# Four expert tiles beside the last three tower rounds of a two-layer audio model

## The chip, the cores and the metric

The kernel is one program on one core of a Trainium2 chip. The metric is the device time of one execution in microseconds. Engines: PE (TensorE, with PEld for its weight loads), DVE (VectorE), ACT (ScalarE), POOL (GpSimd) and SP (SyncE, which here only issues transfers). Each engine works off its own instructions in the order in which they are written; they meet by semaphores.

## The reference

The input is (64, 256, 192) in float32. Layer 0: pairs of steps are pooled by a softmax, which leaves 64 x 128 = 8192 tokens of 192 channels; then a recurrent attention (a scan over 128 steps) and an MLP of 768 hidden units, each behind a layer norm and with a residual. Layer 1: attention of 12 heads, whose softmax runs over the queries, and a mixture of experts:

```
logits = flat @ router_w.T                      # 8 experts
top_w, top_i = top_k(softmax(logits), 2); top_w /= top_w.sum()
out += w_e * (gelu(flat @ w1[e] + b1[e]) @ w2[e] + b2[e])   # for each expert e, of its tokens
```

So 16,384 pairs of token and expert are to be computed, each with two matrices of 192 x 768.

## The kernel before

**Tower.** The 64 sequences go in 16 groups of four (`NG` = 16, numbered 0 to 15; 512 tokens each). A round runs the stages of several groups side by side (`stages`): the first stage (pooling and recurrent attention), the MLP, the attention of layer 1, and routing. The order of the stages' steps on each engine is written out by hand in that engine's `round_`. The loop over rounds ends with rounds in which ever fewer stages have a group: in the three rounds that begin with `r_places(12)`, `(13)` and `(14)` the first stage has none.

Attention takes a group in four tiles of 128 queries and each in two halves: `c_scores` (PE) writes four banks, `c_max` (DVE) reads them, `c_exps` (ACT) writes the probabilities, `c_values` scales (DVE) and multiplies (PE), `c_project` and `c_attn_add` finish. The next tile's scores wait for the exps of this one, since they use the same banks.

**Routing.** `r_pick` finds the two best experts (DVE), `r_places` counts with matmuls (PE), `r_place` turns counts into row numbers (DVE), and `r_scatter` writes each token's normalised row twice to a table in DRAM, `expert_rows_in`, which has a region for each expert (POOL, eight indirect DMAs a group). When the last but one group is counted, `pad_rows` knows where a region can end, and SP writes two blocks of 512 empty rows there for each expert (16 stores, L477). When all groups are counted, DVE works out a table of tiles (L1647 to L1711): which expert and which rows each tile has. SP waits for the table, for the last scatter and for the last store of the tower's output before it loads anything for the experts.

**Expert stage.** There are 32 full tiles of 512 rows (`NF`) and 7 that are half as long. Weights are split into a high and a low part, and so are rows and hidden values, so that several passes of a fast matmul give the precision of float32: `e_transposes` (8 transposes), `e_up` (6 blocks of 5 matmuls of 512 columns, four banks), `e_gelu` (ACT, twice per block, once rounded to the high part), `e_low` (DVE), `e_down` (4 blocks of 12 matmuls, four banks), `e_result` (DVE) and `e_add` (POOL, four indirect DMAs that add to the output in DRAM). POOL makes the low part of w1, ACT its high part, DVE both of w2. Loads run one to four tiles ahead.

The buffers of the expert stage lie where those of the tower were. The change touches `rounds`, the end of SP's, PE's, ACT's, POOL's and DVE's programs for the tower, `r_places`, `r_place` and the table.

Of the kernel before, what the change touches and what calls it, by code (L numbers as in the profile page):

```python
# [5 lines left out]
ALU = mybir.AluOpType  # L6
# [39 lines left out]
def build_tower(nc, a, out):  # L46
# [16 lines left out]
    NF, EH = NB * T * 2 // ET, ET // 2  # L63
# [15 lines left out]
    with ExitStack() as ctx:  # L79
# [25 lines left out]
        w_tok = sg("w_tok", [P, KC, C])  # L105
        w_k = sg("w_k", [P, KC, C])
        w_v = sg("w_v", [P, KC, C])
        w_r = sg("w_r", [P, KC, C])
        w_o = sg("w_o", [P, KC, C])
        chan = sg("chan", [P, 5, KC])  # L110
        decay = sg("decay", [P, KC * G, T])
# [16 lines left out]
        hA = sg("hA", [P, G, C])  # L128
        hA_kept = sg("hA_kept", [P, G, C])
        hnA = sg("hnA", [P, G, C])  # L130
# [4 lines left out]
        hTA = sg("hTA", [P, KC * G, T + 1])  # L135
        tanh_r = sg("tanh_r", [P, KC * N])
        o_s = sg("o_s", [P, 1 + KC * N])
        p_s = sg("p_s", [P, 1 + KC * N])
        q_s = sg("q_s", [P, 1 + KC * N])
        sy = sg("sy", [P, KC * N])  # L140

        buf = [sg(f"wkv{n}", [P, KC * N]) for n in range(6)]

        def flat(n):
            return buf[n][:, :]

        def steps(n):
            return buf[n][:, :].rearrange("p (s t) -> p s t", t=T)

        diff, z_s = steps(0), flat(0)  # L150
        xr, keep = flat(1), steps(1)
        xk, take = flat(2), flat(2)
        xv, take_v = flat(3), flat(3)
        dT = flat(4)
        tanh_d = buf[5][:, 0:G * C].rearrange("p (t c) -> p t c", c=C)

        k_s = sg("k_s", [P, KC * N])
        v_c = sg("v_c", [P, KC * N])
# [62 lines left out]
        mth = buf[0][:, 0:E * MAXT].rearrange("p (e m) -> p e m", m=MAXT)  # L221
# [3 lines left out]
        over = buf[1][:, 0:E * MAXT].rearrange("p (e m) -> p e m", m=MAXT)  # L225
        over_half = buf[2][:, 0:E * MAXT].rearrange("p (e m) -> p e m", m=MAXT)
# [21 lines left out]
        ok_f = sg("ok_f", [P, NT])  # L248

# [3 lines left out]
        def ring(depth, name, shape, dt=F32):  # L253
# [34 lines left out]
            b1_in b1_psum b1_ready b1_stored  # L288
            w_high w_low w2_split e_xT_psum x_high x_low e_up_psum e_hid e_hid_low e_down_psum
# [32 lines left out]
        def rounds(engine, round_):  # L322

            for i in range(-1, 5):
                round_(i)
            with engine.Fori(5, NG - 1) as i:
                round_(i)
            for i in range(NG - 1, NG + 4):  # L330
                round_(i)
# [39 lines left out]
        def added(t, d):  # L371
# [5 lines left out]
            return 16 * (ES * min(j, NF) + ES // 2 * max(j - NF, 0))  # L377

# [10 lines left out]
        def _(sp):  # L389
# [73 lines left out]
            store_h(NG - 4)  # L463
# [1372 lines left out]
```

## Time and profile before

| what | us |
|---|---|
| median of 3 runs (lowest, highest) | 1876.86 (1875.06, 1876.97) |
| profiled execution | 1862.02 |
| its span | 1859.1 |
| PE, DVE, ACT, POOL busy | 1608.5, 1451.9, 1199.9, 746.2 |
| mean granted clock of TensorE | 0.924 |

The span runs from the first instruction to the last. Busy time is an average over stages with different limits; the rows below take single stretches. A granted clock of 1 is the upper of TensorE's two levels, 2.4 GHz, and 0.5 is the lower, 1.2 GHz; a value between is a mean over time.

### The profile page before, as it was taken

The numbers are of one execution on the slowest core, as the hardware profiler recorded it, in microseconds if no ns is written. First come the engines' busy times: TensorE is split into PE (matmuls) and PEld (weight loads), VectorE is DVE, ScalarE is ACT, GpSimd is POOL, SyncE is SP. The second block draws the span as 40 slices with busy tenths as digits, with TensorE's granted clock in tenths as the row PEclk, the third lists the DMA queues.
The fourth block names the chain that finished last, engine by engine and source line by source line (L and its number), as shares of the span: only waits on it lengthen the run. The fifth ranks groups of instructions, "written<-read, shape, count | busy, mean of one in ns | idle before, by whom it ended". The sixth has DMA issues, their size and how long they took to land.

```text
span 1859.1 us, 32863 instructions
## 1 busy us (share of the span) xinstructions
PE 1608.5 (87%) x10537; PEld 1219.4 (66%) x10537; DVE 1451.9 (78%) x2783; ACT 1199.9 (65%) x3205; POOL 746.2 (40%) x743
## 2 busy tenths in 40 slices
PE   4467999989989989989989889762999999999986
PEld 2244666656666656656656566552899999999976
DVE  5676888888788888788788863333899898998996
ACT  2135778777677777777777766652766666666643
POOL 0001132332332341342342330313477776777765
PEclk8689999999999999999999988755999999999987
DMA  4000010110110110110110100164476776766662
GB/s 115 26 26 18 18 50 27 42 49 25 40 49 25 40 49 25 40 49 25 40 49 9 41 24 10 44 216 142 125 175 156 161 172 162 174 155 163 168 150 55
DMA packets 121801, 145.36 MB, mean 78 GB/s; under 512 B 21009, under 2 KB 100354, under 8 KB 121730
## 3 DMA queue, kind: packets, MB, share of 16 engines
q1 hardware_dynamic: 92368, 113.00, 20.1%
q0 software_dynamic: 26592, 29.92, 8.6%
q10 hardware_dynamic: 2770, 1.56, 0.3%
q8 instruction: 37, 0.61, 0.1%
q14 instruction: 34, 0.28, 0.0%
HBM read 92.74 MB, written 46.77 MB: 75 GB/s over the span
## 4 chain that ended last, share of the span: by engine, by line
PE 68%; DVE 14%; ACT 8%; issue 5%; POOL 3%; DMA 1%; SPq 0%; DVEq 0%; POOLq 0%; ACTq 0%
PE ps L884 12%; PE ps L897 9%; PE ps L666 7%; PE ps L551 5%; PE ps L741 5%; PE ps L899 4%; PE ps L538 3%; PE ps L653 3%; PE ps L555 3%; PE ps L757 3%; PE ps L770 3%; PE ps L699 2%; ACT probs L1038 2%; PE ps L687 2%; PE ps L658 2%
## 5 line engine op out<-in xcount | busy, mean ns | idle before, releaser
L1277 POOL DMA_INDIRECT out<-ey,etoken x142 | 252.2, 1776 | 146.1 <-DVE ey L1775 57.0
L1038 ACT ACTIVATE probs<-ps,nmax 128x128 f32<-128x128 f32 x768 | 270.9, 387 | 39.4 <-DVE nmax L1500 39.4
L897 PE MATMUL ps<-w_hl,h_hi 128*128 128x384 f32 x852 | 256.1, 370 | 11.9 <-DVE ey L1775 11.9
L1150 ACT ACTIVATE h_full<-ps,eb 128x512 f32<-128x512 f32 (+1 forms) x234 | 158.4, 677 | 152.8 <-PE ps L884 152.6
L899 PE MATMUL ps<-w_hl,h_lo 128*128 128x192 f32 x852 | 217.0, 255 | 0.0
L1500 DVE TENSOR_REDUCE nmax<-ps 128x6 f32<-128x768 f32 x128 | 121.2, 950 | 105.4 <-PE ps L741 104.0
L1038 ACT ACTIVATION_READ_ACCUMULATOR probs<-ps,nmax 128x1 f32 x768 | 174.4, 227 | 0.0
L897 PEld LDWEIGHTS ps<-w_hl,h_hi 128*128 128x128 f32 x852 | 165.0, 194 | 13.0 <-issue 11.4
L1267 POOL TENSOR_TENSOR w_lo<-w_raw,w_hi 128x1536 fp32r<-128x1536 f32 x39 | 156.4, 4011 | 40.3 <-ACT w_hi L1130 40.3
L899 PEld LDWEIGHTS ps<-w_hl,h_lo 128*128 128x128 f32 x852 | 167.6, 197 | 0.0
L1151 ACT ACTIVATE h_hi<-ps,eb 128x512 fp32r<-128x512 f32 (+1 forms) x234 | 159.6, 682 | 0.0
L1245 POOL DMA_INDIRECT expert_rows_in<-rowR,slot_i x128 | 139.6, 1091 | 47.6 <-issue 45.6
L1735 DVE TENSOR_TENSOR h_lo<-h_full,h_hi 128x512 fp32r<-128x512 f32 (+1 forms) x234 | 143.9, 668 | 15.5 <-ACT h_hi L1151 14.7
L884 PE MATMUL ps<-x_hl,w_hi 128*128 128x512 f32 (+1 forms) x468 | 139.9, 381 | 8.8 <-DVE x_hl L1742 8.5
L741 PE MATMUL ps<-qT,kT 32*128 32x128 f32 x1536 | 128.7, 309 | 17.7 <-ACT qT L1032 12.3
L1201 POOL TENSOR_SCALAR shiftR<-mvR 128x4 f32<-128x4 f32 x16 | 26.8, 1675 | 291.6 <-DVE mvR L1534 291.6
L741 PEld LDWEIGHTS ps<-qT,kT 32*128 32x128 f32 x1536 | 103.8, 205 | 55.4 <-issue 38.3
L884 PE MATMUL ps<-x_hl,w_lo 128*128 128x512 f32 (+1 forms) x468 | 137.3, 375 | 0.0
L666 PE MATMUL ps<-w_down,hid 128*128 128x192 f32 x768 | 135.6, 330 | 1.4 <-ACT hid L1018 1.4
L653 PE MATMUL ps<-hTB,w_up 128*128 128x512 f32 x192 | 104.9, 660 | 30.4 <-ACT hid L1018 19.2
L666 PEld LDWEIGHTS ps<-w_down,hid 128*128 128x128 f32 x768 | 123.6, 190 | 5.8 <-ACT hid L1018 2.2
L1201 POOL TENSOR_SCALAR shiftC<-mvC 128x4 f32<-128x4 f32 x16 | 3.9, 241 | 283.0 <-DVE mvC L1351 283.0
(274 smaller groups left out, 3847.7 us busy)
## 6 DMA issues: line engine op xcount, KB each, us to landing
w_raw<-in_L_ffn_w SPq DMA_DIRECT2D x39, 576.0 KB, 4.8
ex<-expert_rows_in SPq DMA_DIRECT2D x32, 528.0 KB, 5.3
w_raw<-in_L_ffn_w SPq DMA_DIRECT2D x39, 384.0 KB, 4.9
w_raw<-in_L_ffn_w SPq DMA_DIRECT2D x78, 192.0 KB, 5.5
xt<-in_x SPq DMA_DIRECT2D x16, 768.0 KB, 4.6
expert_rows_in<-xt SPq DMA_DIRECT2D x17, 528.0 KB, 6.8
hA_kept<-hA SPq DMA_DIRECT2D x16, 384.0 KB
out<-resC SPq DMA_DIRECT2D x16, 384.0 KB, 2.6
```

The source lines that it names most:

```text
L653: nc.tensor.matmul(ps[:, 2 + m % 2, :], w_up[:, m % 2, m * P:(m + 1) * P], hTB[:, m % 2, :], start=True, stop=False)
L666: last = nc.tensor.matmul(ps[:, 2 + t // 2, (t % 2) * C:(t % 2 + 1) * C], hid[:, m, t * T:(t + 1) * T], w_down[:, m, :], start=(m == 0), s ...
L741: last = nc.tensor.matmul(ps[:, 4 + j, heads], kT[rows, t, heads], qT[rows, t % 2, heads], start=True, stop=True)
L884: last = nc.tensor.matmul(ps[:, m % 4, 0:n_rows], w, x, start=(n == 0), stop=(n == len(terms) - 1))
L897: nc.tensor.matmul(ps[:, 4 + s, 0:2 * C], h_hi[b][:, m, q], w2_hl[b][:, m, :], start=(m == 0), stop=False)
L899: last = nc.tensor.matmul(ps[:, 4 + s, 0:C], h_lo[b][:, m, q], w2_hl[b][:, m, 0:C], start=False, stop=(m == FM - 1))
L1038: last = nc.scalar.activation(probs[:, t % 2, HJ * c + j, :], ps[:, 4 + j, c * P:(c + 1) * P], ACT.Exp, bias=nmax[:, t, j, c:c + 1], accum ...
L1150: nc.scalar.activation(h_full[:, m, 0:n], ps[:, m % 4, 0:n], ACT.Gelu, bias=eb1[u][:, m:m + 1])
L1151: nc.scalar.activation(h_hi[b][:, m, 0:n], ps[:, m % 4, 0:n], ACT.Gelu, bias=eb1[u][:, m:m + 1]).then_inc(S["e_hid"], 1)
L1267: nc.gpsimd.tensor_tensor(w1_lo[b][:, :, :], w1_raw[b][:, :, :], w1_hi[b][:, :, :].bitcast(F32), ALU.subtract).then_inc(S["w_low"], 1)
L1277: nc.gpsimd.indirect_dma_start(total, bass.IndirectOffsetOnAxis(ap=etoken[u][:, s:s + 1], axis=0), ey[b][:, s, :], None, bounds_check=NB * ...
L1735: nc.vector.tensor_tensor(h_lo[b][:, m, 0:n], h_full[:, m, 0:n], h_hi[b][:, m, 0:n].bitcast(F32), ALU.subtract).then_inc(S["e_hid_low"], 1)
```

## The change

`NK` = 4 full tiles leave the expert stage (`NF` is 28) and are computed as "front tiles" 0 to 3 while the last three tower rounds run. They take rows of the first `FG` = 12 groups, whose counts are known in `r_place(12)`: 18 short DVE instructions (`front_counts`, `front_table`) give each front tile its expert and first row. The last rounds, which were further turns of `round_`, are now written out as one list per engine, `last_rounds`, in which the front tiles' steps stand between those of the tower. A front tile has one set of buffers, in the place of the first stage's (free when the last `hB` is made), and two banks, 0 and 1, for its transposes, its six up blocks and its four down blocks in turn. DVE makes both parts of w1 and of w2. The final table takes the front tiles off the counts and moves the first rows on. The expert stage's loads wait until the front tiles' results are added.

```
-    NF, EH = NB * T * 2 // ET, ET // 2
+    NK, FG = 4, NG - 4
+    NF, EH = NB * T * 2 // ET - NK, ET // 2
...
+            def front_loads(f):
+                if f == 0:
+                    sp.wait_ge(S["f_table"], 1)
+                    sp.wait_ge(S["b1_stored"], 16)
+                    sp.wait_ge(S["scattered"], 16 * 2 * G * FG)
+                    sp.wait_ge(S["hB_ready"], NG)
+                else:
+                    sp.wait_ge(S["f_w2"], f)
...
+                sp.dma_start(f_w1_raw[:, 0, :], ...).then_inc(S["f_in"], 16)
+                for half in range(2):
+                    sp.dma_start(f_w1_raw[half * CL:(half + 1) * CL, 1, :], ...).then_inc(S["f_in"], 16)
+                if f > 0:
+                    sp.wait_ge(S["f_added"], 16 * ES * f)
...
+                sp.dma_start(f_x[:, :, :], rows_in[bass.ds(at, ET), :]...).then_inc(S["f_in"], 16)
+                sp.dma_start(f_b1[:, :], ...)
+                sp.dma_start(f_b2[:, :], ...)
+                sp.dma_start(f_w2_raw[:, :, :], ...)
+            front_loads(0)
             store_h(NG - 3)
+            front_loads(1)
             store_h(NG - 2)
...
             sp.wait_ge(S["pads_ready"], 1)
             for e in range(E):
...
+            front_loads(2)
             store_h(NG - 1)
+            front_loads(3)
...
+            sp.wait_ge(S["f_added"], 16 * ES * NK)
             expert_steps(sp, e_step, 0)
```

PE's new steps, and where the front tiles stand in its list (each step of the tower is as before; `...` are steps of the tower):

```
+            def f_transposes(f):
+                pe.wait_ge(S["f_in"], front_in(f))
+                if f == 0:
+                    pe.wait_ge(S["hB_ready"], NG)
+                else:
+                    pe.wait_ge(S["f_y"], ES * f)
...
+            def f_up(f, m):
+                if m == 0:
+                    pe.wait_ge(S["f_x_low"], f + 1)
+                    pe.wait_ge(S["f_w1"], f + 1)
+                if m >= 2:
+                    pe.wait_ge(S["f_hid"], FM * f + m - 1)
...
+            def f_down(f, s):
+                if s == 0:
+                    pe.wait_ge(S["f_hid"], FM * f + FM)
+                    pe.wait_ge(S["f_hid_low"], FM * f + FM)
+                    pe.wait_ge(S["f_w2"], f + 1)
+                if s >= 2:
+                    pe.wait_ge(S["f_y"], ES * f + s - 1)
...
+                c_queries(NG - 3, 3, NG - 2)
+                f_transposes(0)
+                c_values(NG - 3, 1, NG - 2)
...
+                c_queries(NG - 2, 3, NG - 1)
+                f_transposes(1)
+                c_values(NG - 2, 1, NG - 1)
...
+                c_values(NG - 1, 0, None)
+                c_scores(NG - 1, 2, 0)
+                f_transposes(2)
+                c_scores(NG - 1, 2, 1)
+                c_queries(NG - 1, 3, None)
+                f_up(2, 0)
...
+                c_values(NG - 1, 1, None)
+                c_scores(NG - 1, 3, 0)
+                c_project(NG - 1, 0)
+                f_down(2, 0)
+                f_down(2, 1)
+                c_scores(NG - 1, 3, 1)
+                f_down(2, 2)
+                f_down(2, 3)
...
+                c_project(NG - 1, 3)
+                r_transposes(NG - 1, None)
+                f_transposes(3)
+                r_logits(NG - 1)
+                f_up(3, 0)
+                r_places(NG - 1)
+                f_up(3, 1)
...
```

Between the first two of these, `f_up(0, ...)` and the first three `f_down(0, ...)` stand ahead of `c_queries(14, 0)`, and `f_up(1, ...)` and `f_down(1, ...)` between `c_transposes(15)` and `c_queries(15, 0)`. `f_transposes`, `f_weights1` and `f_pick` wait until all seven transfers of a front tile are there (`front_in`); `f_up` computes a block in 5 matmuls into bank `m % 2`, `f_down` one in 12 matmuls into bank `s % 2`. On DVE:

```
+                c_values(NG - 2, 1)
+                f_weights1(1)
+                f_pick(1)
+                c_max(NG - 2, 3, 0)
...
+                c_max(NG - 1, 1, 1)
+                c_values(NG - 1, 0)
+                f_weights1(2)
+                c_max(NG - 1, 2, 0)
+                f_pick(2)
+                f_rows(2)
+                f_weights2(2)
+                f_low(2, (0,))
+                f_low(2, (1,))
+                c_max(NG - 1, 2, 1)
...
+                c_attn_add(NG - 1, 3)
+                f_weights1(3)
+                f_pick(3)
+                f_rows(3)
+                r_pick(NG - 1)
+                r_place(NG - 1)
+                f_weights2(3)
...
```

and on POOL:

```
+                r_scatter(NG - 3)
+                f_add(0)
+                rstd(NG - 1, "c", ...)
...
+                f_add(1)
+                r_scatter(NG - 2)
+                f_add(2)
+                rstd(NG - 1, "r", ...)
...
+                r_scatter(NG - 1)
+                f_add(3)
```

ACT has `f_gelu(2, (0, 1))`, `(2, 3)` and `(4, 5)` between the exps of the third tile's first and second half of group 15.

## Rows read from the trace of the kernel before

**Rows 1.** Timeline of PE, experts: start, us, engine, line, count [idle before].
```profile
1297.00 1.22 PE L884 MATMUL ps<-x_hl,w_hi 128*128 128x512 f32 x2 [2.64 <-DVE x_hl L1742]
...
1318.05 1.03 PE L865 MATMUL ps<-ident,ex 128*128 128x128 f32 x8
...
1739.13 1.03 PE L865 MATMUL ps<-ident,ex 128*128 128x128 f32 x8
```

**Rows 2.** Windows: last rounds, tail, one tile: us, busy by engine, clock, DMA.
```profile
1079.04:1146.50 67.46, 58.34 (x408) 43.05 (x407) 33.57 (x96) 43.38 (x153) 16.56 (x30) 0.82 0.07 23
1146.50:1211.13 64.63, 50.12 (x367) 39.13 (x366) 23.39 (x82) 39.11 (x148) 14.80 (x26) 0.77 0.09 32
1211.13:1267.30 56.17, 36.54 (x262) 28.84 (x262) 17.70 (x57) 26.97 (x122) 10.55 (x17) 0.53 0.56 181
1267.30:1297.00 29.70, 2.45 (x14) 1.88 (x14) 12.39 (x49) 2.69 (x3) 12.05 (x12) 0.50 0.55 170
1332.57:1347.09 14.52, 14.52 (x87) 13.29 (x86) 13.57 (x16) 9.35 (x15) 10.21 (x5) 1.00 0.57 106
```

**Rows 3.** Timeline of PE: the marks of the last tower rounds.
```profile
1156.21 0.94 PE L741 MATMUL ps<-qT,kT 32*128 32x128 f32 x12
...
1187.69 1.14 PE L538 MATMUL ps<-ident,hnC 128*128 128x128 f32 x8
...
1218.22 2.25 PE L741 MATMUL ps<-qT,kT 32*128 32x128 f32 x24 [0.58 <-ACT qT L1032]
...
1251.08 1.65 PE L770 MATMUL ps<-w_ao,oT 128*128 128x192 f32 x4 [0.53 <-ACT oT L1046]
```

**Rows 4.** Windows: ahead of two marks, and the final table.
```profile
1133.60:1156.21 22.61, 19.51 (x94) 12.25 (x92) 7.51 (x43) 17.11 (x33) 2.74 (x6) 0.92 0.00 1
...
1187.69:1218.22 30.53, 20.65 (x127) 16.09 (x125) 11.61 (x58) 13.64 (x33) 6.56 (x15) 0.72 0.20 67
...
1268.69:1279.69 11.00, 0.19 (x1) 0.10 (x1) 10.06 (x42) 0.00 (x0) 8.00 (x8) 0.50 0.24 87
```

**Rows 5.** Timeline of DVE: keys of group 13, padding rows, values of group 15.
```profile
1083.50 1.95 DVE L1492 TENSOR_TENSOR kT<-ps,gamma 128x384 f32<-128x384 f32 x4 [0.96 <-PE ps L699]
...
1213.00 0.15 DVE L1548 TENSOR_TENSOR pad_row<-n_tok,region_off 1x8 int32<-1x8 f32 x1
...
1228.47 0.36 DVE L1510 TENSOR_TENSOR vpad<-v_s,rsums 128x192 f32<-128x192 f32 x1
```

**Rows 6.** Timeline of SP's queue: pad stores, and the first expert load.
```profile
1214.14 25.14 SPq L477 DMA_DIRECT2D expert_rows_in<-xt  x16
...
1282.02 0.37 SPq L502 DMA_DIRECT2D w_raw<-in_L_ffn_w  x1
```

**Rows 7.** Chain of waits: start us, us, what (the first rows loaded).
```profile
1286.35 6.00 DMA ex<-expert_rows_in
```

**Rows 8.** Groups by form, 1318-1739: count, busy us, mean ns, idle before.
```profile
L1277 POOL DMA_INDIRECT out<-ey,etoken x112 | 200.5, 1791 | 107.6 <-DMA out<-ey,etoken 41.3 <-DVE ey L1775 33.2 <-issue 30.2
...
L1151 ACT ACTIVATE h_hi<-ps,eb 128x512 fp32r<-128x512 f32 x175 | 126.4, 722 | 0.0
...
L1775 DVE TENSOR_TENSOR ey<-ey,eweight 128x768 f32<-128x768 f32 x29 | 73.6, 2538 | 1.0
...
L1772 DVE TENSOR_TENSOR ey<-ps,ey 128x768 f32<-128x768 f32 x29 | 27.8, 957 | 1.0
...
L1728 DVE TENSOR_TENSOR w_hl<-w_raw,w_hl 128x1152 fp32r<-128x1152 f32 x29 | 39.4, 1358 | 1.0
```

**Rows 9.** DMA issues: count, KB each, median us to landing.
```profile
expert_rows_in<-xt SPq DMA_DIRECT2D x17, 528.0 KB, 6.8
...
expert_rows_in<-rowR,slot_i POOLq DMA_INDIRECT x128, 2.5
```

**Rows 10.** Timeline of ACT: a table load between the tower's stages.
```profile
1140.31 1.28 ACT L1018 ACT_TABLE_LOAD   x1
1141.64 0.69 ACT L1018 ACTIVATE hid<-ps,b_up 128x512 f32<-128x512 f32 x1
```

More of the change, by code:

```diff
@@ new lines, in build_tower, with flat, steps @@
+        hA = sa("hA", [P, G, C])
+        hnA = sa("hnA", [P, G, C])
+        hTA = sa("hTA", [P, KC * G, T + 1])
+        tanh_r = sa("tanh_r", [P, KC * N])
+        o_s = sa("o_s", [P, 1 + KC * N])
+        p_s = sa("p_s", [P, 1 + KC * N])
+        q_s = sa("q_s", [P, 1 + KC * N])
+        k_s = sa("k_s", [P, KC * N])
+        v_c = sa("v_c", [P, KC * N])
+        buf = [sa(f"wkv{n}", [P, KC * N]) for n in range(6)]
+        def flat(n):
+            return buf[n][:, :]
+        def steps(n):
+            return buf[n][:, :].rearrange("p (s t) -> p s t", t=T)
@@ new lines, in build_tower, with sf @@
+        diff, z_s = steps(0), flat(0)
+        xr, keep = flat(1), steps(1)
+        xk, take = flat(2), flat(2)
+        xv, take_v = flat(3), flat(3)
+        dT = flat(4)
+        tanh_d = buf[5][:, 0:G * C].rearrange("p (t c) -> p t c", c=C)
+        first_stage.close()
+        front_tiles = ExitStack()
+        def sf(name, shape, dt=F32):
+            return front_tiles.enter_context(nc.sbuf_tensor(name, shape, dt))
+        f_w1_raw = sf("f_w1_raw", [P, 2, F])
+        f_w2_raw = sf("f_w2_raw", [P, FM, C])
@@ L329, in rounds @@
                 round_(i)
-            for i in range(NG - 1, NG + 4):
-                round_(i)
+            round_(NG - 1)
         def expert_steps(engine, step, first):
@@ L794, in r_places @@
                 nc.tensor.matmul(place3, ones_bf[:, :], all_of(run_bf[:, :], G), start=False, stop=False)
+                if isinstance(g, int) and g == FG:
+                    nc.tensor.matmul(ps[:, 7, G * E:(G + 1) * E], ones_bf[:, :], run_bf[:, :], start=False, stop=False)
                 for t in range(G - 1):
@@ L1653, in _ @@
             link(nc.vector.tensor_copy(n_tok[:, :], ps[:, 7, 0:E]))
+            link(nc.vector.scalar_tensor_tensor(n_tok[:, :], front_of[:, :], float(-ET), n_tok[:, :], ALU.mult, ALU.add))
             def per(ap, n, shape):
@@ L1695, in _ @@
                                          per(lane8[:, 0, :], 1, [P, NT, E]), ALU.is_equal))
+            link(nc.vector.tensor_tensor(moved[:, :, :], its[:, :, :], per(front_of[:, :], 1, [P, NT, E]), ALU.mult))
+            link(nc.vector.tensor_reduce(moved_f[:, :], moved[:, :, :], AX.X, ALU.add))
             link(nc.vector.tensor_tensor(its[:, :, :], its[:, :, :], per(units[:, 0:E], 1, [P, NT, E]), ALU.mult))
@@ L1702, in _ @@
             nc.vector.tensor_scalar(ok_f[:, :], exp_f[:, :], float(E), None, ALU.is_lt)
+            link(nc.vector.tensor_tensor(off_f[:, :], off_f[:, :], moved_f[:, :], ALU.add))
             link(nc.vector.scalar_tensor_tensor(off_f[:, :], off_f[:, :], float(ET), place_in[:, :],
```

539 lines of the change are left out of this document (506 added, 33 removed).

## The prediction

> **What bounds the kernel now.** I read the stretches first. The expert stage is bound by TensorE alone: from 1318.05 to 1739.13 us the transposes of one tile follow those of the tile before at 29 equal distances, (1739.13 - 1318.05) / 29 = 14.52 us [rows 1], and in one such stretch PE is busy 14.52 of 14.52 us at full clock [rows 2]. The reader is to see that a tile taken out of this stage gives back 14.52 us, no more and no less. The three last tower rounds look different: of 67.5, 64.6 and 56.2 us PE is busy 58.3, 50.1 and 36.5, the granted clock is 0.82, 0.77 and 0.53, and in the 29.7 us before the first expert matmul PE works 2.45 us [rows 2]. So 1079.04 to 1297.00 us (218 us) has room for the four tiles' PE time, 4 x 14.52 = 58.1 us, by its sum. But these rounds are a chain of short steps through PE, DVE, ACT and POOL in a fixed order per engine, so I follow the marks of that chain [rows 3]: the first scores of group 14 (1156.21), the transposes of group 15 (1187.69), the first scores of group 15 (1218.22), its last projection (1251.08). A tower matmul at half clock takes close to twice its time, and whether that counts is seen from what the next step waits for.
>
> **The sum, against the profiled execution** (1862.02 us; its span is 1859.1). The median of the timed runs is 1876.86, 14.8 us more; I add the difference found here to that median.
>
> *Removed:* four full tiles of the expert stage, 4 x 14.52 = -58.1 us [rows 1]. The split tiles at the end stay as many, so nothing else in that stage moves.
>
> *Front table and first loads: +4.* 18 short DVE instructions go into the last steady round behind the places of group 12. The final table's 42 take 11.0 us [rows 4], 0.26 each with wide ones among them; a narrow link is about 0.2. That is 3.6 to 4.7 us, of which the 0.96 us that DVE waits before the keys of group 13 [rows 5] hides one. DVE is full there, so about 3 us pass on to the scores and to the last hB, which releases tile 0's loads. The seven transfers take, as at the expert stage's start, some 10 us from the first issue (1282.02, [rows 6]) to the rows' landing (1286.35 + 6.00, [rows 7]); PE meets them one or two us early. Bounds: 0 (all hidden) to 8.
>
> *Tile 0: +12.* Its matmuls cost 14.5 us of PE, nearly all of it ahead of the first scores of group 14. In the 22.6 us before these PE is idle 22.61 - 19.51 = 3.1 us [rows 4], which the tile can fill; its twelve gelus (0.72 each, [rows 8], 8.7 us of ACT) hold PE some 1 us, since two banks let PE run only one block ahead. Bounds: 4 (ACT and PE share it better) to 15.
>
> *Tile 1: +8.* Its rows may load only when tile 0's results are added: four indirect DMAs of 1.79 us each with 0.27 us of issue before each (30.2 over 112, [rows 8]) are 8.2, landing 2.5 (the scatters', [rows 9]), then rows, biases and w2 are issued and land in some 7.5. From tile 0's last result that is 18 us, while PE reaches the transposes of tile 1 after about 10. Half of the 8 us is hidden by the softmax chain behind it: +4. From the transposes of group 15 to its first scores, 30.5 us before (1187.69 to 1218.22), PE is busy 20.65 us at clock 0.72 [rows 4], some 17 at full clock; with 13.7 of tile 1 that is 31, and with the waits on gelu and on q, k and v some 34: +4. Bounds: 0 to 14.
>
> *Tile 2: +28.* This term decides. SP's program has tile 2's loads behind the 16 pad stores, and these are held by bandwidth: issued from 1214.14, SP is done with them 25.14 us later [rows 6], 1.57 us for 528 KB each, with 6.8 us to landing [rows 9]. They start when the padding rows are known (1213.00, [rows 5]), five us before the first scores of group 15. So tile 2's first load is issued no sooner than 26 us after that mark, and its last byte is there after some 36.5 (4.4 us of issues, some 6 of landing). DVE has the split of w1 of tile 2 ahead of the maximum of the third softmax tile, where it arrives about 14 us after the mark (before: the scaled values at 1228.47, 15.5 after it [rows 5]); PE has the transposes of tile 2 ahead of the scores' second half. Both stand for 36.5 - 14 = 22 us, and behind them ACT and the whole last attention. To this comes +6 for the tile itself: twelve gelus and two table loads in ACT's chain, the two halves of w1 on DVE (by 1152 elements in 1.36 us [rows 8], 1536 take 1.8, and the cast 1.2), less what runs under the softmax. Bounds for the wait: 0 to 27.
>
> A table load stands as 1.28 us, and the gelu behind it starts 0.05 us after its end [rows 10]: 2.6 for the pair. The Trainium skill (ScalarE: Activation LUTs, What ACT_TABLE_LOAD costs) adds a drain and gives some 2.66 us for every switch; the trace does not show that drain. By the page the sum would be 2.7 us higher.
>
> *Tile 3 and the table: +23.* Before, the last projection ends at 1252.7 [rows 3] and the first expert matmul starts at 1297.00 [rows 1]: 44 us. Now SP loads tile 3 only behind the store of that group, its rows wait for tile 2's additions, and all is there after some 14 us; DVE splits w1 (3 us) and the rows (1.3) ahead of picking the last experts; six blocks with gelus at 1.2 us a pair, then down in two banks with a result of 1.2 us before a bank comes free: the last result at about 40. Only then DVE runs the table, 11 us [rows 4] and a little more for the moved tiles; 2.3 us later SP issues the first expert load, and 15 us after that the first matmul starts (1282.02 to 1297.00). 40 + 11.5 + 2.3 + 15 = 69 with the clock at half until PE is busy again; against 44 that is +25, and I take 23, since r_scatter and the additions of tile 3 (8.4 us and landing) run beside the table. Bounds: 12 (loads earlier, clock full) to 30.
>
> Tower rounds and tail: 4 + 12 + 8 + 28 + 23 = +75; less 58.1: **+17 us**. In the profile 1879, as a median 1876.86 + 17 = 1894 us.
>
> A second place for the skill, against this change: DVE's multiply of two SBUF operands takes 2.54 us where the same shape with one operand in PSUM takes 0.96 [rows 8]. The Trainium skill (SBUF — State Buffer, Who interferes with whom) says that a DVE instruction with two SBUF inputs and a GpSimd instruction that reads SBUF take a shared port in turn, each for its whole length. The splits and the low parts of the front tiles are of this kind and now meet the scatters and additions. By the rule the sum would be higher, by up to a descriptor step (1.79 us) for each meeting; as a rival it stands below.
>
> **The rivals.** *Pads don't hold tile 2 (faster).* The place is SP's queue between the pad stores and tile 2's loads; the price is the 22 us. If the loads were there when DVE comes, the sum is 75 - 22 - 58 = -5: 1872 us. It decides from about 19 us after the padding rows on: landing sooner, the change is no loss. For it: the DMA engines are idle before and behind the pads. Against it: 25.14 us of issues in one queue [rows 6].
>
> *All of it is hidden (faster).* PE works 147 of the 218 us, much of it at half clock [rows 2]; with the front tiles the clock stays up, each tower matmul costs less, and only tile 3's serial part and the front table remain: 4 + 23 + some 5 - 58 = -26, 1851 us. For it: granted clock 0.53 in the third round. Against: two of the waits (tile 1's and 2's loads) are not PE's.
>
> *DVE and POOL in each other's way (slower).* If half of the 24 two-operand low parts, the eight splits and sixteen result multiplies lose 0.8 us each to POOL (half of 2.54 - 0.96), 24 x 0.8 = 19 us, two thirds of it on the path: +13 on top, 1907 us. For it: the 2.54 us. Against: in the tower POOL works a quarter of the time, against 10 of 14.5 us in a tile.
>
> *The change does not do what it says:* fewer tiles leave the expert stage, or the time per tile there changes; by equal distances over 29 tiles that is unlikely.
>
> **How the numbers follow.** Forecast (pads hold tile 2, tail serial): 0.52, own range 1883 to 1905. Pads don't hold: 0.15. All hidden: 0.13. DVE against POOL: 0.17. Not as said: 0.03. A difference within 0.2% (3.8 us) can't be told from none. Faster by more: all of the hidden case, 0.09 of the pads case, 0.03 from the forecast's tail and the last case, 0.25. Within: 0.06 of the pads case, 0.01 of the others, 0.07. Slower: 0.68. For 8 in 10 the range leaves out most of the hidden case (0.13) below and 0.07 above: 1862 to 1908.
>
> **What would show it.** Right: 25 full tiles at 14.52 us and the first expert matmul some 75 us later; SP's pad stores again 25 us long and tile 2's loads behind them; PE idle for about 20 us before tile 2's transposes, and DVE before its cast of w1, both released by a DMA; the table after tile 3's last result. Wrong: tile 2's loads landing within 19 us of the padding rows, a tile period above 14.6 us, or a first expert matmul less than 58 us later than now.

## The result, and the profile after

| | before | after |
|---|---|---|
| median of the timed runs | 1876.91 us (8 runs, 1872.21 to 1880.09) | 1885.88 us (8 runs, 1882.29 to 1892.23) |
| profiled execution | 1862.02 us, span 1859.1 | 1882.29 us, span 1880.3 |
| mean granted clock | 0.924 | 0.931 |

The changed kernel takes 1.0051 of the time before (95% interval 1.0036 to 1.0066), some 9 us more. Timed again beside other runs of the kernel before it took 1.0071 (1.0055 to 1.0088; 1886.33 against 1871.21 us). It is slower by half a percent, inside the forecast's own range of 1883 to 1905 us and 8 us under the point of 1894.

First the windows of the kernel after, from the first scores of group 15 on; the columns are those of [rows 2].

```profile
core 0: us, PE busy (x) PEld busy (x) DVE busy (x) ACT busy (x) POOL busy (x), PEclk, DMA share, GB/s
1245.33:1315.10 69.77, 38.83 (x303) 30.93 (x303) 26.41 (x52) 32.23 (x123) 17.26 (x14) 0.68 0.57 166
1315.10:1384.71 69.61, 26.57 (x125) 21.95 (x124) 30.61 (x103) 16.05 (x24) 24.67 (x24) 0.66 0.44 115
1384.71:1783.54 398.83, 395.17 (x2304) 359.10 (x2305) 362.65 (x456) 260.53 (x389) 279.06 (x129) 0.99 0.68 163
1783.54:1880.00 96.46, 73.29 (x503) 70.53 (x501) 79.48 (x138) 45.37 (x100) 63.72 (x32) 0.93 0.51 118
```

The reader is to see two stretches of about 70 us in which PE works 38.8 and 26.6 us, and behind them an expert stage that PE fills (395.17 of 398.83 us). With four tiles more, this stretch, from the first expert matmul to the first half tile, took 456.65 us in the kernel before.

The marks on PE, which answer to [rows 3] and [rows 1]:

```profile
1203.51 1.75 PE L897 MATMUL ps<-ident,f_x 128*128 128x128 f32 x7 [6.29 <-DMA f_w_raw<-in_L_ffn_w]
1245.33 0.94 PE L825 MATMUL ps<-qT,kT 32*128 32x128 f32 x18 [0.58 <-ACT qT L1308]
1257.12 1.65 PE L825 MATMUL ps<-qT,kT 32*128 32x128 f32 x12
1283.14 1.97 PE L897 MATMUL ps<-ident,f_x 128*128 128x128 f32 x8 [24.36 <-DMA f_w_raw<-in_L_ffn_w]
1314.19 0.92 PE L854 MATMUL ps<-w_ao,oT 128*128 128x192 f32 x4 [0.53 <-ACT oT L1322]
1322.80 1.97 PE L622 MATMUL ps<-ident,rowR 128*128 128x128 f32 x8 [7.69 <-ACT rowR L1197]
1331.51 1.97 PE L897 MATMUL ps<-ident,f_x 128*128 128x128 f32 x8 [6.74 <-DMA f_w_raw<-in_L_ffn_w]
1380.10 1.97 PE L1141 MATMUL ps<-ident,ex 128*128 128x128 f32 x8 [23.19 <-DMA ex<-expert_rows_in]
1384.71 0.80 PE L1160 MATMUL ps<-x_hl,w_hi 128*128 128x512 f32 x1 [2.65 <-DVE x_hl L2389]
```

Each of the transposes on L897 for tiles 1, 2 and 3 waits for a load; that of tile 2 waits 24.36 us. SP's queue says why (it answers to [rows 6]):

```profile
1236.52 0.68 SPq L553 DMA_DIRECT2D expert_rows_in<-xt  x1
1241.91 25.44 SPq L559 DMA_DIRECT2D expert_rows_in<-xt  x16
1268.75 1.30 SPq L529 DMA_DIRECT2D f_w_raw<-in_L_ffn_w  x1
1270.25 2.46 SPq L531 DMA_DIRECT2D f_w_raw<-in_L_ffn_w  x2
1274.58 0.35 SPq L536 DMA_DIRECT2D f_x<-expert_rows_in  x1
```

And DVE, whose last work ends at 1255.2, stands in front of the cast of w1, with the maximum of the third softmax tile queued behind it:

```profile
1254.86 0.36 DVE L1937 TENSOR_TENSOR vpad<-v_s,rsums 128x192 f32<-128x192 f32 x1
1283.12 0.96 DVE L2072 CAST f_w_hi<-f_w_raw 128x1536 fp32r<-128x1536 f32 x1 [27.90 <-DMA f_w_raw<-in_L_ffn_w]
```

The tail: the last result of tile 3, then the table on DVE, then SP's first expert load.

```profile
1357.71 0.36 DVE L2119 TENSOR_TENSOR f_x<-f_x,f_weight 128x192 f32<-128x192 f32 x1
1357.98 0.17 DVE L2291 CAST pair<-pair_i 128x8 f32<-128x8 int32 x1
...
1369.40 0.17 DVE L2358 CAST tile_row<-off_f 1x35 int32<-1x35 f32 x1
```

```profile
1370.52 0.33 SPq L586 DMA_DIRECT2D w_raw<-in_L_ffn_w  x1
```

**One table for all kernels.** Below, each profile is cut at the same marks on PE: first scores of group 13, 14 and 15, end of the last projection, first expert matmul, first half tile, end of the span. Each entry is the distance of two such marks in us.

| kernel | start to scores 13 | round 1 (13 to 14) | round 2 (14 to 15) | round 3 (15 to last projection) | tail (to expert matmul) | to first half tile | half tiles |
|---|---|---|---|---|---|---|---|
| before | 1088.76 | 67.45 | 62.01 | 34.51 | 44.27 | 456.65 | 105.45 |
| before, again | 1091.53 | 70.89 | 66.07 | 36.21 | 44.06 | 456.96 | 103.98 |
| after | 1097.65 | 80.98 | 66.70 | 69.78 | 69.60 | 398.83 | 96.76 |
| after, again | 1100.96 | 81.35 | 67.10 | 69.84 | 70.12 | 398.77 | 101.46 |
| loads ahead of pads | 1094.38 | 82.57 | 66.93 | 51.74 | 71.36 | 398.56 | 99.16 |
| two tiles | 1092.35 | 81.68 | 67.74 | 39.01 | 45.03 | 427.64 | 104.85 |
| three tiles | 1096.84 | 81.18 | 70.40 | 69.19 | 45.85 | 412.08 | 102.96 |
| three, loads ahead | 1093.14 | 81.32 | 70.51 | 51.75 | 45.78 | 412.78 | 100.32 |
| three, loads ahead, two row buffers | 1093.84 | 82.41 | 66.07 | 44.58 | 45.66 | 413.25 | 98.09 |
| four, loads ahead, two row buffers | 1093.02 | 81.33 | 66.59 | 44.85 | 67.39 | 398.13 | 100.99 |
| two tiles, pads in pairs | 1092.91 | 81.33 | 70.02 | 39.07 | 44.20 | 427.43 | 101.40 |
| two tiles, DVE's program shifted | 1097.86 | 82.61 | 67.08 | 38.58 | 45.32 | 426.78 | 103.12 |
| two tiles, two row buffers | 1093.63 | 82.51 | 66.00 | 39.38 | 44.14 | 428.43 | 102.25 |
| fastest kernel without tile 0 | 1092.32 | 77.41 | 59.72 | 44.10 | 46.34 | 427.99 | 102.92 |

### The profile page after: what moved, and what is told of

The parts are those of the page before. It is cut to its first block, busy times and chain, and to the rows that moved or that the text cites. A ratio compares the mean times of both kernels' runs of the same rounds, so it can differ in the third digit from the quotient of the medians.

```text
span 1880.3 us, 32761 instructions
## 1 busy us (share of the span) xinstructions
PE 1604.6 (85%) x10538; PEld 1206.6 (64%) x10538; DVE 1463.4 (78%) x2847; ACT 1199.8 (64%) x3205; POOL 730.8 (39%) x739
## 4 chain that ended last, share of the span: by engine, by line
PE 59%; DVE 16%; ACT 7%; issue 7%; DMA 4%; POOL 3%; SPq 2%; POOLq 0%; DVEq 0%; ACTq 0%
PE ps L1160 7%; PE ps L750 7%; PE ps L1173 6%; PE ps L635 5%; PE ps L825 5%; PE ps L737 3%; PE ps L622 3%; PE ps L639 3%; PE ps L1175 2%; PE ps L854 2%; PE ps L783 2%; PE ps L841 2%; DMA out<-ey,etoken 2%; PE ps L771 2%; PE ps L742 2%
## 5 line engine op out<-in xcount | busy, mean ns | idle before, releaser
L1703 POOL DMA_INDIRECT out<-ey,etoken x126 | 221.7, 1760 | 125.0 <-DMA out<-ey,etoken 51.8
L1173 PE MATMUL ps<-w_hl,h_hi 128*128 128x384 f32 x756 | 222.9, 365 | 9.0 <-DVE ey L2422 8.7
L1534 ACT ACTIVATE h_full<-ps,eb 128x512 f32<-128x512 f32 (+1 forms) x210 | 141.4, 673 | 123.8 <-PE ps L1160 122.4
L1175 PE MATMUL ps<-w_hl,h_lo 128*128 128x192 f32 x756 | 190.6, 252 | 0.0
L1693 POOL TENSOR_TENSOR w_lo<-w_raw,w_hi 128x1536 fp32r<-128x1536 f32 x35 | 140.5, 4014 | 41.0 <-ACT w_hi L1514 40.9
L1173 PEld LDWEIGHTS ps<-w_hl,h_hi 128*128 128x128 f32 x756 | 143.6, 190 | 10.4 <-issue 7.8
L1175 PEld LDWEIGHTS ps<-w_hl,h_lo 128*128 128x128 f32 x756 | 146.1, 193 | 0.0
L2382 DVE TENSOR_TENSOR h_lo<-h_full,h_hi 128x512 fp32r<-128x512 f32 (+1 forms) x210 | 136.9, 709 | 11.4 <-ACT h_hi L1535 10.4
L1535 ACT ACTIVATE h_hi<-ps,eb 128x512 fp32r<-128x512 f32 (+1 forms) x210 | 142.5, 679 | 0.0
L1160 PE MATMUL ps<-x_hl,w_hi 128*128 128x512 f32 (+1 forms) x420 | 123.4, 375 | 11.2 <-DVE x_hl L2389 11.2
L1870 DVE RECIPROCAL wkv<-wkv 128x256 f32<-128x256 f32 x64 | 111.0, 1741 | 0.6
```

The source lines that it names most:

```text
L1160: last = nc.tensor.matmul(ps[:, m % 4, 0:n_rows], w, x, start=(n == 0), stop=(n == len(terms) - 1))
L1173: nc.tensor.matmul(ps[:, 4 + s, 0:2 * C], h_hi[b][:, m, q], w2_hl[b][:, m, :], start=(m == 0), stop=False)
L1175: last = nc.tensor.matmul(ps[:, 4 + s, 0:C], h_lo[b][:, m, q], w2_hl[b][:, m, 0:C], start=False, stop=(m == FM - 1))
L1534: nc.scalar.activation(h_full[:, m, 0:n], ps[:, m % 4, 0:n], ACT.Gelu, bias=eb1[u][:, m:m + 1])
L1535: nc.scalar.activation(h_hi[b][:, m, 0:n], ps[:, m % 4, 0:n], ACT.Gelu, bias=eb1[u][:, m:m + 1]).then_inc(S["e_hid"], 1)
L1693: nc.gpsimd.tensor_tensor(w1_lo[b][:, :, :], w1_raw[b][:, :, :], w1_hi[b][:, :, :].bitcast(F32), ALU.subtract).then_inc(S["w_low"], 1)
```

## The experiments

**The kernel before, again** (b0_before_again; no edit).

> The kernel before, unchanged, for a second trace of it. Its first profiled execution (1862.02 us) lies 14.9 us under its median of 1876.91. Theory A: what the first trace lacks lies outside the three last rounds (the steady tower rounds and the half tiles at the end), so that the stretch from the places of group 12 to the first expert matmul is again 218 us (216 to 221), and the places of group 12 come at about 1086 instead of 1079.04, as in the changed kernel. Rival: it lies inside that stretch, which then takes 225 us or more, and the terms measured against the first trace are too large by as much. If the places come at 1079 again, the 7.5 us by which they are later in the changed kernel are the change's own (its buffers lie at other addresses).

Measured: 1872.24 us, span 1869.7. The places of group 12 come at 1081.81, and from there to the first expert matmul it takes 226.95 us (1308.76 - 1081.81) against 217.96. The rival holds: the first trace was 9 us short inside the very stretch that the prediction was built on. The rows show where. DVE stands before three maxima with a releaser that the profile calls remote; the first trace has no such row.

```profile
1114.35 0.96 DVE L1500 TENSOR_REDUCE nmax<-ps 128x6 f32<-128x768 f32 x1 [8.24 <-remote]
...
1238.42 0.96 DVE L1500 TENSOR_REDUCE nmax<-ps 128x6 f32<-128x768 f32 x1 [5.17 <-remote]
```

The third (7.34 us) lies between them. What DVE waits for there is told with the kernel of two tiles below. So a term is best taken against both traces.

**Tile 2's loads ahead of the pad stores** (e1_loads_first).

```
+            front_loads(2)
             sp.wait_ge(S["pads_ready"], 1)
             for e in range(E):
...
-            front_loads(2)
             store_h(NG - 1)
```

> The changed kernel, with SP's loads for tile 2 placed ahead of the 16 pad stores (behind the one store that needs no places); nothing is left out. In the changed kernel's trace the first load is issued at 1268.75, when the pads are through, and DVE waits 27.9 us for it. Theory A (pads hold tile 2): the rows can then be loaded as soon as tile 1's additions have landed, about 1257, all is there at about 1264, DVE waits 9 instead of 27.9 us: 19 us less, 1885.9 - 19 = 1867 us (ratio to before 0.995), and the pads, begun at about 1258, are done long before the last scatter. Rival B (something else holds the last attention as long: tile 1's additions, the scatter of group 14, the pads now beside the loads on the DMA engines): at most 5 us less, 1881 to 1886.

Measured: 1868.29 us, 0.9976 of before (0.9964 to 0.9987). Theory A holds, though the ratio that it said was 0.995: the third round falls from 69.8 to 51.74, by 18.1 us. The pads are as long as ever, but now behind the loads, and PE waits 6.13 us instead of 24.36.

```profile
1255.88 0.08 SPq L536 DMA_DIRECT2D f_x<-expert_rows_in  x1
...
1258.79 25.08 SPq L560 DMA_DIRECT2D expert_rows_in<-xt  x16
```

```profile
1263.46 1.76 PE L897 MATMUL ps<-ident,f_x 128*128 128x128 f32 x7 [6.13 <-DMA f_w_raw<-in_L_ffn_w]
```

This one move turns the change from slower to faster.

**Two front tiles, and three** (e2_two_tiles, e3_three_tiles).

```
-    NK, FG = 4, NG - 4
+    NK, FG = 2, NG - 4
```

Every step of tiles 2 and 3 is left out of the engines' orders; with three tiles NK is 3 and only tile 3's are.

> The changed kernel with two front tiles (0 and 1) instead of four; tiles 2 and 3 are done in the expert stage again; nothing is left out. Theory A (each term as measured: tile 2 costs 35 us, tile 3 and the table behind it 25, a tile in the expert stage 14.52): 1885.9 - 35 - 25 + 29 = 1855 us (ratio 0.988), with the stretch from the last projection to the first expert matmul at 44 to 46 us again. Rival B (with the tiles gone the third round is idle and its clock falls, so that a good part of what they cost comes back in its tower matmuls): 1865 to 1875.

> The changed kernel with three front tiles (0 to 2); tile 3 is done in the expert stage again; nothing is left out. Theory A: the tail falls back from 69.6 to about 44 to 47 us, and one tile of 14.52 comes back: 1885.9 - 25 + 14.5 = 1875 us (ratio 0.999). Rival B (tile 2's additions, its last landing at about 1320, or the last scatter hold the first expert load, not tile 3): the tail stays above 58 us and the time above 1886.

Measured: two tiles 1858.61 us, 0.9922 (0.9909 to 0.9935); three tiles 1875.69 us, 1.0012 (0.9999 to 1.0025). With three the tail falls from 69.6 to 45.85, by 23.8 us, and 13.3 come back in the expert stage: tile 3 lost about 10 us net, as theory A has it. With two, the third round falls to 39.01 and the tail to 45.03; theory A's mechanism holds, but its 1855 was missed by 3.6 us and its ratio of 0.988 by 0.4%. The third round stays some 3 to 4 us above that of the kernel before (34.51 and 36.21), and in it stands a wait that nobody had foreseen:

```profile
1251.30 0.36 DVE L1903 TENSOR_TENSOR vpad<-v_s,rsums 128x192 f32<-128x192 f32 x1
1262.46 0.96 DVE L1893 TENSOR_REDUCE nmax<-ps 128x6 f32<-128x768 f32 x1 [10.80 <-remote]
```

PE's scores for both halves of that tile start at 1253.57 and take 2.25 us by the profile, which models the ends of matmuls; DVE begins at 1262.46. The expectations below call the releaser none of the core's engines, and that is not so. The maximum waits for one semaphore (`scores_psum`), which only PE's score matmuls raise, and the trace has it rising at 1262.43, 7.6 us after the start of the last of these matmuls; at places without such a wait it rises 0.3 to 0.5 us after it. The profile says remote because the end that it models and the signal lie too far apart to be matched. In the second trace of the kernel before the same semaphore rises at 1114.33 and 1238.40, just ahead of the two rows shown. So DVE waits for a late signal of PE, and two more runs ask what makes it late.

**Pads in pairs** (e6_two_pads_paired; on the kernel with two tiles).

```
             for e in range(E):
+                if e > 0:
+                    sp.wait_ge(S["pads_stored"], 16 * (2 * e + 1))
                 at = sp.value_load(pad_row[0:1, e:e + 1], min_val=e * REGION, max_val=(e + 1) * REGION - 2 * ET)
```

> The kernel with two front tiles, with each pair of pad stores waiting until the pair before has landed, so that at most two (1.06 MB) are queued; nothing is left out. In the kernel with two tiles DVE stands 10.8 us (to 1262.46) ahead of a maximum whose input is there, with a releaser that is none of the core's engines, while the pads take up the DMA engines; one packet of an instruction queue falls into that time. Theory A (DVE's next instructions are read through the same DMA engines, behind the queued pads): with two pads queued the wait falls under 4 us and the stretch from the first scores of group 15 to the last projection from 39.0 to about 34.5, 1858.6 - 4.5 = 1854 us; the pads take about 40 us instead of 25 and still end ahead of the last scatter. Rival B (it is another wait, of the order in that round): the stretch stays at 39 and the time at 1858 to 1860.

Measured: 1859.02 us, 0.9937 (0.9919 to 0.9956); pads 45.78 us long, third round 39.07. Theory A falls: the wait is there in two pieces, 10.07 us together.

```profile
1260.61 0.96 DVE L1895 TENSOR_REDUCE nmax<-ps 128x6 f32<-128x768 f32 x1 [6.46 <-remote]
1265.17 0.96 DVE L1895 TENSOR_REDUCE nmax<-ps 128x6 f32<-128x768 f32 x1 [3.61 <-remote]
```

**DVE's program shifted** (e10_shifted; on the kernel with two tiles).

```
                 c_max(NG - 1, 0, 1)
+                for n in range(32):
+                    nc.vector.memset(over_half[:, n // MAXT, n % MAXT:n % MAXT + 1], 0.0)
                 c_max(NG - 1, 1, 0)
```

> The kernel with two front tiles, with 32 small memsets (128x1) put into DVE's program behind the second maximum of group 15, some ten instructions ahead of the maximum before which DVE stood 10.8 us (two tiles), 10.1 in two pieces (pads in pairs) and 11.2 (two tiles, two row buffers) with no releaser in the core; the computation is the reference's. It asks what that gap belongs to. Theory A (a place in DVE's program, where its next instructions are not there yet): the gap moves into the memsets, about ten of them in, with 8 to 11 us, and the maximum of the third softmax tile follows without a gap of its own above 5 us. Rival B (the work or the moment there, the pads in flight among it): the memsets run through in 2 to 3 us and the gap of 10 us stays ahead of that maximum. Time 1857 to 1861 by either.

Measured: 1860.27 us, 0.9912 (0.9884 to 0.9939). The memsets run through in 0.49 us, and the gap stays where it was:

```profile
1250.31 0.49 DVE L2208 MEMSET over_half<- 128x1 f32 x32
...
1267.81 0.96 DVE L1893 TENSOR_REDUCE nmax<-ps 128x6 f32<-128x768 f32 x1 [10.37 <-remote]
```

So it is no place in DVE's program. Neither is it the number of queued pads, by the run before. Here too DVE waits for PE's signal, which rises at 1267.79. The wait is PE's; what holds PE stays open.

**Three tiles with the loads ahead, and with two row buffers besides** (e4_three_loads_first, e5_three_two_rows).

The edit for the two row buffers:

```
-        f_x = sf("f_x", [P, ES, ROW])
+        f_xs = [sf(f"f_x{n}", [P, ES, ROW]) for n in range(2)]
...
-                if f > 0:
-                    sp.wait_ge(S["f_added"], 16 * ES * f)           # then x, b1, b2, w2
+                if f > 1:
+                    sp.wait_ge(S["f_added"], 16 * ES * (f - 1))     # then x, w2
+                if f > 0:
+                    sp.wait_ge(S["f_y"], ES * f)                    # then b1, b2
```

Tile f uses the buffer f % 2, and on DVE the choice of tokens and weights stands right ahead of the tile's first low part.

> The changed kernel with three front tiles (0 to 2; tile 3 in the expert stage again) and with tile 2's loads ahead of the pad stores; nothing is left out. Theory A (the two prices are independent): three tiles measured 1.0012 of before; the loads ahead of the pads took 18 us off the third round (69.8 to 51.7), so 1.0012 - 18/1872 = 0.9916, 1856 us. Rival B (with three tiles the pads, now later, meet the last scatter and the table, and give the gain back in the tail): the tail above 55 us instead of 45.9, and 1866 or more.

> As the kernel with three front tiles and the loads ahead of the pads, and besides with two buffers for a front tile's rows, so that the rows and w2 of tiles 1 and 2 no longer wait until the additions of the tile before have landed, only its biases for the last result; the choice of tokens and weights stands ahead of the first low part; nothing is left out. Theory A (the waits of 6 to 8 us that PE still has ahead of the transposes of tiles 1 and 2 are those additions, and half of each is on the path): 6 to 10 us under the kernel with three tiles and loads ahead, 1846 to 1850. Rival B (behind these waits PE only meets the softmax chain sooner, as half of tile 1's wait was costed): within 2 us of that kernel, 1855 to 1857.

Measured: 1854.60 us, 0.9911 (0.9894 to 0.9928), where 1856 was expected; and 1846.92 us, 0.9868 (0.9848 to 0.9889), where theory A said 1846 to 1850. The prices of tile 3 and of the pads are independent, as theory A had it. With the second buffer PE no longer waits at all ahead of tile 2:

```profile
1254.12 1.65 PE L826 MATMUL ps<-qT,kT 32*128 32x128 f32 x12
1255.70 1.97 PE L898 MATMUL ps<-ident,f_x 128*128 128x128 f32 x8
```

The second round falls by 4.4 us (70.51 to 66.07), the third by 7.2 (51.75 to 44.58). Of the kernels tried this is the fastest: 25 us under the kernel before and some 34 to 38 under the change (0.9868 against 1.0051 to 1.0071).

**Two tiles with two row buffers** (e7_two_two_rows; both edits above).

> The kernel with two front tiles, with two buffers for a front tile's rows (tile 1's rows and w2 don't wait for tile 0's additions); nothing is left out. Theory A (tile 1's wait of 6 to 8 us ahead of its transposes is half on the path): the stretch between the first scores of group 14 and of group 15 falls from 67.7 to about 64, 1854 to 1856 us. Rival B (it is hidden by the softmax chain): 1858 to 1860.

Measured: 1856.43 us, 0.9918 (0.9896 to 0.9941). Second round 66.00 instead of 67.74, third 39.38. The difference in time to the kernel with two tiles is inside the intervals: inconclusive, and less than theory A said. Tile 1's wait was worth 1.7 to 4.4 us, not more.

**Without the first tile** (e8_without_first; the fastest kernel with every step of tile 0 left out and tiles 1 and 2 renumbered).

> The kernel with three front tiles, loads ahead of the pads and two row buffers, without the tile beside the first of the three rounds: two front tiles, at the places of tiles 1 and 2; the front table stays; nothing is left out. It prices tile 0 alone. Theory A (tile 0 costs the first round what was measured, 80 to 82 us from the first scores of group 13 to those of group 14 against 67.5 and 70.9 in two traces of the kernel before, so 11 to 14 us, hardly less than the 14.5 of a tile in the expert stage): the first round falls to 69 to 71 us, and with one more tile in the expert stage 1847 + 14.5 - 12.5 = 1849 us (1847 to 1851). Rival B (the first round is long for another reason, the 9.8 us for which DVE waits ahead of its first maximum there): it stays above 77 us and the time is 1855 or more.

Measured: 1857.07 us, 0.9929 (0.9912 to 0.9946), 10 us above the fastest. Round 1 takes 77.41 us, round 2 59.72, round 3 44.10, the half tiles 102.92. Theory A fails by 8 us, and rival B's two numbers come out. Tile 0 costs less than was read off the first round: 5.0 us there and 6.35 in the second, 11.4 in all, for the 14.7 us that it saves in the expert stage. So the tile accounts for some 3 of the 10 us; the half tiles are 4.8 us longer here than in the fastest kernel, a difference as large as that between two executions of the changed kernel. Round 1 is long without the tile, and DVE stands twice for some 10 us, the second time until the first scores of group 14 come:

```profile
1115.54 0.96 DVE L1895 TENSOR_REDUCE nmax<-ps 128x6 f32<-128x768 f32 x1 [9.88 <-PE ps L825]
...
1170.72 0.96 DVE L1895 TENSOR_REDUCE nmax<-ps 128x6 f32<-128x768 f32 x1 [10.21 <-PE ps L825]
```

**Four tiles with both edits** (e9_four_mended).

> The changed kernel with all four front tiles, only with tile 2's loads ahead of the pad stores and two row buffers; nothing is left out. It prices tile 3 on a kernel without the other waits. Theory A (tile 3 and the table behind it stand in a row: 25 us of tail for 14.5 us of expert stage): 1847 + 10.5 = 1857 us, tail 68 to 71 us. Rival B (with the row buffer tile 3's loads no longer wait for tile 2's additions, and most of the tile goes beside the last router steps): tail 58 to 62 us, 1848.

Measured: 1856.59 us, 0.992 (0.9902 to 0.9938). Tail 67.39, just under theory A's 68 to 71, and its time (1857). The row buffer brings tile 3's loads only a little forward (PE waits 3.24 us ahead of its transposes instead of 6.74); the serial row of tile 3, table and loads stays. By the times a tile there costs 10 us more than it saves; the table shows 21.7 us of tail for 15.1 us of expert stage, and the rest in other stretches.

**The changed kernel, again** (a1_after_again; no edit).

> The changed kernel once more, for a second trace and on the same chip as the others. Theory A (the terms are the kernel's own): the third round 68 to 71 us, the tail 68 to 72, from the first scores of group 13 to those of group 14 80 to 83, ratio to before 1.004 to 1.007. Rival B (a part of the extra 10 us of the profile over the timed median's difference belongs to the execution): one of these stretches is 5 us or more off.

Measured: 1886.33 us, 1.0071 (1.0055 to 1.0088). All stretches that the change touches repeat within 0.6 us (80.98 and 81.35, 66.70 and 67.10, 69.78 and 69.84, 69.60 and 70.12); what differs between the two executions is ahead of them (1097.65 and 1100.96) and in the half tiles (96.76 and 101.46). Theory A.

## Why the prediction was right, and where it was off

Against the mean of two traces each (before 1859.1 and 1869.7, after 1880.3 and 1889.6):

| term | forecast | measured |
|---|---|---|
| removed tiles | -58.1 | 398.8 - 456.8 = -58.0 |
| front table and first loads | +4 | 10.86 - 9.72 = +1.1 (places of group 12 to scores 13) |
| tile 0 (round 1) | +12 | 81.17 - 69.17 = +12.0 |
| tile 1 (round 2) | +8 | 66.90 - 64.04 = +2.9 |
| tile 2 (round 3) | +28 | 69.81 - 35.36 = +34.5 |
| tile 3 and table (tail) | +23 | 69.86 - 44.17 = +25.7 |
| sum | +17 | +18.2 |

That the sum came out within 1.2 us is in part luck: the front table and tile 1 were costed 8.0 us too high together, tile 2 and the tail 9.2 us too low. The range holds the measured median with 3 us to spare at its lower end, since the median rose by only half of what the terms carry (below).

Outside these, the steady rounds came 8.0 us later (the instructions there are the same; the places of group 12 come at 1079.0 to 1090.3 us over all kernels, and at 1081.9 in the kernel with four tiles and both edits) and the half tiles were 5.6 us shorter. With the 8.0 us the first expert matmul comes 84 us later, where the prediction's sign was some 75.

- **Removed tiles: right.** In the trace after, 1404.56 to 1769.02 us hold 25 distances, 14.58 us each in the mean and 14.52 but for three longer ones (14.71, 15.47 and 14.81).
- **Tile 2 decides: right in mechanism, mis-sized in its parts.** The signs came: pads of 25.44 us, tile 2's loads behind them, PE idle for 24.36 us and DVE for 27.90. The 22 us for the pads were 18.1 (loads ahead of pads). The 6 for the tile itself were 9 against the kernel before (44.6 against 35.4, with neither wait left), and 5.2 against the kernel with two tiles and the same row buffers (39.38), whose third round has a late signal of PE in it (11.17 us). What the step left out is a second wait behind the first: tile 1's additions must land before tile 2's rows load. The pads covered it, and with them gone it cost 7.2 us until a second row buffer took it away. 18.1 + 7.2 + 9 = 34.
- **Tile 1: the step sized too large.** The second half of the term took 20.65 us at a granted clock of 0.72 for some 17 at full clock; by proportion they are 14.9. PE waited for its loads, 6.29 us, as forecast, but most of it and of the tile lies under the softmax chain; two buffers took off 1.7 to 4.4 us.
- **Tile 0: right as a sum, not in its working.** Only 5 of the 12 us are the tile's, by the run without it; the rest is a longer first round with DVE's waits of some 10 us, and the tile shows again in the second round (6.35). The prediction had no term for these waits, so that the 12 came out is luck.
- **Tile 3 and table: right.** Last result at 1358.1, table until 1369.57 (11.6 us), first expert load 1370.52, 14.2 us to the first matmul: the forecast row of 40 + 11.5 + 2.3 + 15 came out as 43 + 11.6 + 0.9 + 14.2. The 2 us that the forecast took off the row's +25 did not show (+25.7). Taking the tile out gave 23.8 us of tail back, and 21.7 on the kernel with both edits (67.39 against 45.66).
- **Clock.** The granted clock of round 3 rose from 0.55 (0.50 in the second trace) to 0.68 and that of the tail from 0.50 to 0.66; PE works 38.8 us in round 3 where it had 26.7, and 26.6 in the tail where it had 8.1. The full hiding that the second rival hoped for did not follow: PE's waits of 24.36 and 23.19 us there end with loads.
- **Rivals.** Pads don't hold: false here, and true as a design (0.9976 once they don't). All hidden: false. DVE against POOL: false for the front tiles. All 16 result multiplies of two SBUF operands took 0.36 us and all 24 low parts 0.66 to 0.74, those beside the last scatters (POOL from 1341.32, low parts to 1348.5) among them:

```profile
L2119 DVE TENSOR_TENSOR f_x<-f_x,f_weight x16: 357/358/359, 1170.1 to 1357.7; 128x192 f32<-128x192 f32 x16
```

```profile
L2107 DVE TENSOR_TENSOR f_h_lo<-f_full,f_h_hi x24: 659/693/735, 1154.3 to 1348.5; 128x512 fp32r<-128x512 f32 x24
```

(The columns of these two: least, median and largest ns of one.) The 2.54 us of [rows 8], on which this rival stood, is a mean of two cases. In the kernel before the multiply takes 0.96 us in the 7 of the 29 tiles in which POOL does nothing beside it. In the other 22 it takes 2.50 to 4.12 us: there POOL's low part of w1 runs beside it, and the multiply ends 0.8 us after POOL's instruction.

```profile
1345.83 0.96 DVE L1775 TENSOR_TENSOR ey<-ey,eweight 128x768 f32<-128x768 f32 x1
...
1370.70 4.11 POOL L1267 TENSOR_TENSOR w_lo<-w_raw,w_hi 128x1536 fp32r<-128x1536 f32 x1
1372.23 3.40 DVE L1775 TENSOR_TENSOR ey<-ey,eweight 128x768 f32<-128x768 f32 x1
```

The front tiles have no such instruction on POOL, since DVE makes both parts of w1 there. What meets their splits and low parts are small operations and issues of indirect DMAs, and there it is POOL that waits. An issue that starts while DVE's split of w2 runs takes 2.19 us, where the first issue of the groups before it takes 1.0 to 1.13, and it ends 1.0 us after the split. In the kernel with four tiles and both edits three issues beside such splits took 2.22, 1.80 and 2.19 us.

```profile
1341.14 1.36 DVE L2101 TENSOR_TENSOR f_w_hl<-f_w_raw,f_w_hl 128x1152 fp32r<-128x1152 f32 x1
```

```profile
1341.32 2.19 POOL L1629 DMA_INDIRECT expert_rows_in<-rowR,slot_i  x1 [1.01 <-DVE slot_i L2024]
1343.81 0.98 POOL L1629 DMA_INDIRECT expert_rows_in<-rowR,slot_i  x1 [0.30 <-issue]
```

The Trainium skill (SBUF — State Buffer, Who interferes with whom) has a DVE instruction with two SBUF inputs contend with a GpSimd instruction that reads SBUF, and infers that a `tensor_tensor` does not stall the generation of DMA descriptors. The multiply beside the low part of w1 agrees with the first; the issues beside the splits do not agree with the second. The prediction had the rule right and the loser wrong: DVE lost nothing beside these issues, and POOL's loss of about 1 us holds nothing up (its last scatter is issued by 1352.6, the first expert load only at 1370.52).

**Why the time rose less than the sum.** The point was the median of before plus 17. The median of the kernel before differs from one set of runs to another (1871.21 to 1876.91 us), so a ratio taken within a set is the safer comparison. The first trace of before lay 15 us under that median, the second was at the median of its chip (1872.24 and 1872.14); those of after lay 3.6 us under and 5.3 us above theirs. The terms carry +18, the spans +20.6, the timed medians +9.0 and +15.1. The half tiles at the end, costed at no change, were 96.8 and 101.5 us against 105.5 and 104.0; over all kernels they are shorter the more tiles are gone (99.2 and 101.0 for four, 98.1 to 103.0 for three, 101.4 to 104.9 for two), with a scatter as large as that. No run was made on it, and it stays open, as does what of the 8 us in the steady rounds is chance.

## What to carry to other kernels

Work moved beside other work brings its loads into queues where something already stands: read what SP issues just ahead of them before counting idle time as room. Behind a wait that is taken away there is often a second one that it covered (here the additions behind the pads), so price each alone and look again. And move only as many pieces as have a cover: two or three of the four tiles paid, the last, which had only itself to run beside, cost 22 to 26 us for some 15.

## What the runs showed that was not expected

- **PE's scores come late at a few places, and DVE stands there 5 to 11 us.** Ahead of the first maximum of the third softmax tile of group 13 DVE waits 9.80 to 9.93 us in all twelve profiles of changed kernels, the one without tile 0 among them. At the same place it is 3.61 us in the first trace of the kernel before and 8.24 in the second. Whether the change brings it stays open. At the third softmax tile of group 15 the waits are 10.80, 10.37, 11.17 and, in two pieces, 10.07 us in the kernels with tiles 0 and 1 alone, against 3.6 in both traces of the kernel before, and no such wait stands there in the kernels with tile 2. At the place in group 13 the trace of the changed kernel shows PE itself coming slowly, one score matmul in some 0.7 to 1.4 us with no releaser:

```profile
1115.02 0.56 PE L825 MATMUL ps<-qT,kT 32*128 32x128 f32 x1 [0.20 <-issue]
1116.44 0.37 PE L825 MATMUL ps<-qT,kT 32*128 32x128 f32 x1 [0.86 <-issue]
1117.15 0.37 PE L825 MATMUL ps<-qT,kT 32*128 32x128 f32 x1 [0.35 <-issue]
```

```profile
1120.89 0.96 DVE L1927 TENSOR_REDUCE nmax<-ps 128x6 f32<-128x768 f32 x1 [9.80 <-PE ps L825]
```

  Packets of the instruction queues fall into some of these waits and not into others (one at 1252.6 us in the kernel with two tiles; none between 1099.8 and 1125.0 in the second trace of the kernel before, whose wait of 8.24 us ends at 1114.35). The Trainium skill (Runtime: NRT & Kernel Launch, Instruction fetch mechanics) calls the refill of an engine's instructions mostly hidden; the runs neither confirm nor refute that it is at work here. They exclude a place in DVE's program and the number of queued pads, and what holds PE stays open.
- **A row of large stores held the engine that issues it, wherever the row stood.** 16 stores of 528 KB took 23.8 to 26.4 us of SP's time in thirteen profiles of eleven kernels, whatever stood beside them; in pairs that wait for their landing they took 45.78 us, and the kernel's time did not change by more than its interval.
